# Context, keys, probabilities and values as fp16 pairs, and a later tail, in a one-core decoder layer

**Trace summary.** The page is one execution under the profiler, slowest core; times in us unless marked ns, Lnnn a source line. Parts: engine busy times, 40 slices in busy tenths (PEclk is TensorE's granted clock), DMA queues, the critical chain, the costliest instruction groups (busy, mean ns, idle before and its releaser), DMA issues.

```text
span 2828.4 us, 50158 instructions
## 1 busy us (share of the span) xinstructions
PE 2611.0 (92%) x15249; PEld 1457.6 (52%) x15312; DVE 2009.0 (71%) x3905; ACT 1684.8 (60%) x4214; POOL 1104.8 (39%) x907
## 2 busy tenths in 40 slices
PE   0999999999999999967999999999999999999994
PEld 0455555555555555533555555555555555555552
DVE  6766666666666666633878787878777777778784
ACT  1656555555556665534676666666666666675753
POOL 0334434444444444421434353434343434444442
PEclk9999999999999999988999999999999999999997
DMA  4011111111111111114011010101011111111110
GB/s 173 31 53 59 59 59 59 59 59 52 52 51 59 59 59 59 49 64 160 35 48 53 36 59 30 59 30 59 35 54 37 52 37 52 37 52 37 52 45 15
DMA packets 45028, 155.04 MB, mean 55 GB/s; under 512 B 5312, under 2 KB 6592, under 8 KB 44992
## 3 DMA queue, kind: packets, MB, share of 16 engines
q1 hardware_dynamic: 44992, 154.59, 14.8%
HBM read 104.24 MB, written 50.33 MB: 55 GB/s over the span
## 4 chain that ended last, share of the span: by engine, by line
PE 39%; DMA 4%; issue 4%; POOL 4%; DVE 2%; ACT 1%; SPq 0%; POOLq 0%; DVEq 0%; ACTq 0%
PE bt L1697 7%; PE bk L1610 7%; PE ba L1657 5%; DMA cx<-ctx 4%; PE bt L1647 4%; PE bt L1634 3%; PE bt L1704 2%; POOL rnorm L1122 2%; PE ba L1679 2%; PE bu L1679 2%; PE bq L1602 2%; PE bq L1600 2%; PE bq L1601 2%; PE bt L1728 1%; POOL xs L1116 1%
## 5 line engine op out<-in xcount | busy, mean ns | idle before, releaser
L409 POOL TENSOR_TENSOR prob<-prob,rsum 128x512 f32<-128x512 f32 x256 | 277.1, 1095 | 657.3 <-DVE rsum L580 657.3
L462 ACT ACTIVATE prob<-prob,negmax 128x128 f32<-128x128 f32 x1024 | 396.2, 390 | 34.3 <-DVE negmax L576 33.2
L1105 POOL TENSOR_TENSOR qe<-qe,qinv 128x512 f32<-128x512 f32 x256 | 266.6, 1044 | 257.3 <-DVE qinv L1363 256.8
L1369 DVE TENSOR_REDUCE kneg<-bk 128x1 f32<-128x1024 f32 x128 | 156.1, 1219 | 225.4 <-PE bk L1610 225.4
L1179 ACT COPY kext<-bt 128x512 f32<-128x512 f32 x256 | 147.8, 577 | 202.3 <-PE bt L1647 199.3
L1122 POOL TENSOR_TENSOR rnorm<-ssq,x_minus_half 128x8 f32<-128x8 f32 x32 | 52.8, 1649 | 537.6 <-DVE ssq L1470 537.6
L470 ACT COPY probt<-scores 128x512 f32<-128x512 f32 x256 | 144.5, 591 | 194.2 <-PE scores L830 194.2
L1657 PE MATMUL ba<-kext,cxt 128*128 128x512 f32 x512 | 257.5, 595 | 0.0
L1610 PE MATMUL bk<-cx,x_wk 128*128 128x512 f32 x512 | 248.5, 608 | 8.0 <-ACT kexp L1172 8.0
L1697 PE MATMUL bt<-qet,gm 128*128 128x512 f32 x512 | 233.7, 599 | 0.0
L1184 ACT ACTIVATE qe<-qe,x_scale_q 128x512 f32<-128x512 f32 x256 | 182.2, 724 | 68.4 <-DVE qe L1352 64.4
(11 more groups left out here) (187 smaller groups left out, 6060.8 us busy)
## 6 DMA issues: line engine op xcount, KB each, us to landing
xa<-x SPq DMA_DIRECT2D x32, 512.0 KB, 3.7
xres<-x SPq DMA_DIRECT2D x32, 512.0 KB, 4.7
x_dram<-x SPq DMA_DIRECT2D x32, 512.0 KB, 2.9
xn_dram<-xn_all SPq DMA_DIRECT2D x32, 512.0 KB, 2.6
x_xn<-xn_dram SPq DMA_DIRECT2D x32, 512.0 KB, 3.2
cx<-ctx SPq DMA_DIRECT2D x32, 512.0 KB, 5.0
x_res<-x_dram SPq DMA_DIRECT2D x32, 512.0 KB, 5.7
out<-y SPq DMA_DIRECT2D x32, 512.0 KB, 2.6
```

The costliest lines, as they stand in the source:

```text
L409: nc.gpsimd.tensor_tensor(prob[:, k], prob[:, k], rsum[:, k].unsqueeze(2).to_broadcast([P, NG, P]), ALU.mult).then_inc(s_norm, 1)
L462: last = nc.scalar.activation(prob[:, k, g, :], prob[:, k, g, :], ACT.Exp, bias=negmax[:, k, g:g + 1], accum_out=psums[:, k, g:g + 1])
L1105: nc.gpsimd.tensor_tensor(e, e, qinv[:, r, :].unsqueeze(2).to_broadcast([P, XH, XD]), ALU.mult).then_inc(S["q_norm"], 1)
```

**Timings so far.**

| | before |
|---|---|
| median of 3 runs | 2822.94 us |
| the profiled execution: time, span | 2830.53 us, 2828.4 us |
| granted TensorE clock, mean | 0.983 |
| PE busy, share of the span | 92% |
| DVE, ACT, POOL | 71%, 60%, 39% |
| attention loop: first and last of 32 loads of x | 61.6 and 1138.6 us, so 34.7 us a turn |
| second loop: first and last of 32 loads of the normed rows | 1272.7 and 2710.3 us, so 46.4 us a turn |

**Task.**

```python
x = x + attn(layernorm(x))                 # 32 query heads, 8 key heads, head size 32, causal softmax, Wo
x = x + xattn(layernorm(x), ctx, ctx)      # linear cross attention, 8 heads of 64
x = x + ffn(layernorm(x))                  # int8-valued codes, 1024 -> 512 -> 1024
# xattn, q = layernorm(x) and k = v = ctx as (128 channels, 1024 positions):
qh = softmax(Wq q, over the 64 of a head) * 64**-0.5
kh = softmax(Wk k, over the 1024 positions)
context = kh vh^T                          # vh = Wv v
out = Wo (context^T qh) + bo, then divided by its norm over the channels, times g * sqrt(128)
```

**Patch.** Four products change from float32 to three products of fp16 pairs: keys' projection, keys times context, and in the attention loop probabilities times values. The context is split once, in the attention loop, by its power-of-two maximum, stored to DRAM and loaded as pairs by the second loop, now a turn earlier. The high parts of the probabilities are the copy out of PSUM that ScalarE made before; their low parts are a second read of the same PSUM bank, by VectorE, and a bank is free for the next transpose only after it. In the second loop ScalarE makes the high part of the keys from their copy and GpSimd the low part. The tail of each sequence (the second half of attended, the norms, the second half of the feed-forward) moves into the next turn, with one more turn at the end, and the run orders of all engines are written anew. Parts left out of the diff: names, allocation, setup of the key weights, most of the orders.

```diff
@@ phase_attention @@
 def prob_out(c, k):                                   # ScalarE
-    nc.scalar.copy(probt[:, k, :], scores[:, 2 + k % 2, :]).then_inc(s_pte, 1)
+    nc.scalar.activation(probt[:, 0, k, :], scores[:, 2 + k % 2, :], ACT.Copy, scale=PROB_UP).then_inc(s_phi, 1)
+def ctx_high(b):                                      # ScalarE
+    nc.scalar.activation(cx_all[:, 0:E], cx[:, :], ACT.Identity, scale=cup[:, 0:1]).then_inc(s_chi, 1)
+def prob_low(c, k):                                   # VectorE
+    dve.wait_ge(s_phi, 8 * c + k + 1)
+    nc.vector.scalar_tensor_tensor(probt[:, 1, k, :], scores[:, 2 + k % 2, :], PROB_UP, probt[:, 0, k, :], ALU.mult,
+                                   ALU.subtract).then_inc(s_plo, 1)
+def v_low(i):                                         # VectorE
+    nc.vector.scalar_tensor_tensor(v_next[:, 1, :], scores[:, 0, 256:512], V_DOWN, v_next[:, 0, :], ALU.mult,
+                                   ALU.subtract).then_inc(s_vlo, 1)
+def ctx_max(b):                                       # VectorE, with four operations on one column after it
+    nc.vector.tensor_reduce(cmax[:, :], cx[:, :], AX.X, ALU.max, apply_absolute_value=True).then_inc(s_cmax, 1)
+def ctx_all(b):                                       # GpSimd
+    nc.gpsimd.partition_all_reduce(call[:, :], cmax[:, :], P, MAX).then_inc(s_call, 1)
+def ctx_low(b):                                       # VectorE
+    nc.vector.scalar_tensor_tensor(cx_all[:, E:2 * E], cx[:, :], cup[:, 0:1], cx_all[:, 0:E], ALU.mult,
+                                   ALU.subtract).then_inc(s_clo, 1)
 def transpose_prob(c, k):                             # TensorE
-        pe.wait_ge(s_pte, 8 * c + k - 1)
+        pe.wait_ge(s_plo, 8 * c + k - 1)
 def attend(e, n):                                     # TensorE
-    for j in range(NJ):
-        k = NJ * n + j
-        last = nc.tensor.matmul(acc[2 + n][DH * j:DH * j + DH, :], v[:, k * DH:(k + 1) * DH], probt[:, k, :],
-                                start=True, stop=True)
+    for a, w in ((0, 0), (1, 0), (0, 1)):
+        for j in range(NJ):
+            k = NJ * n + j
+            last = nc.tensor.matmul(acc[2 + n][DH * j:DH * j + DH, :], v[:, a, k * DH:(k + 1) * DH], probt[:, w, k, :],
+                                    start=(a == 0 and w == 0), stop=(w == 1))
@@ phase_rest @@
-    tail = bt
+    tail = [bk[:, h, :] for h in range(2)]
-    run(batches - 1, False, True, True)
-    run(batches, False, False, True)
+    run(batches - 2, False, True, True, True, True)
+    run(batches - 1, False, False, True, True, True)
+    run(batches, False, False, False, True, True)
+    run(batches + 1, False, False, False, False, True)
+def key_low(b, s):                                    # GpSimd
+    nc.gpsimd.tensor_tensor(kxl[:, r, :], kext[:, r, :], kxh[:, r, :], ALU.subtract).then_inc(S["kt_low"], 1)
+def key_high(b, s):                                   # ScalarE, after key_out
+    nc.scalar.copy(kxh[:, s % KRING, :], kext[:, s % KRING, :]).then_inc(S["kt_high"], 1)
+def key_bias(b, j):                                   # VectorE, after key_max
+    nc.vector.tensor_scalar(kbias[:, j:j + 1], kneg[:, j:j + 1], kscale, K_UP, ALU.mult, ALU.add).then_inc(S["k_max"], 1)
 def key_project(b, j):                                # TensorE
     for h in range(2):
-        last = nc.tensor.matmul(bk[:, h, :], wk[:, j * P:(j + 1) * P], cx[:, h * BANK:(h + 1) * BANK],
-                                start=True, stop=True)
+        nc.tensor.matmul(bk[:, h, :], wk_hi[:, cols], cx_hi[:, half], start=True, stop=False)
+        nc.tensor.matmul(bk[:, h, :], wk_lo[:, cols], cx_hi[:, half], start=False, stop=False)
+        last = nc.tensor.matmul(bk[:, h, :], wk_hi[:, cols], cx_lo[:, half], start=False, stop=True)
 def context_transpose(b, g):                          # TensorE, g = 0, 1
-    for s in range(4 * g, 4 * g + 4):
-        last = nc.tensor.transpose(b_kt[:, (s % 4) * P:(s % 4 + 1) * P], cx[:, s * P:(s + 1) * P], id32[:, :])
+    for s in range(NS):
+        last = nc.tensor.transpose(b_kt16[:, s, :], (cx_hi, cx_lo)[g][:, s * P:(s + 1) * P], idh[:, :])
 def key_context(b, s):                                # TensorE
-    nc.tensor.matmul(ba[:, :], cxt[:, s, :], kext[:, s % KRING, :], start=(s == 0), stop=(s == NS - 1))
+    nc.tensor.matmul(ba[:, :], cxt[:, 0, s, :], kxh[:, r, :], start=(s == 0), stop=False)
+    nc.tensor.matmul(ba[:, :], cxt[:, 1, s, :], kxh[:, r, :], start=False, stop=False)
+    pe.wait_ge(S["kt_low"], 8 * b + s + 1)
+    nc.tensor.matmul(ba[:, :], cxt[:, 0, s, :], kxl[:, r, :], start=False, stop=(s == NS - 1))
```

More of the change, by code:

```diff
@@ L37 @@
 V_DOWN = 2.0 ** -20
+PROB_UP = 2.0 ** 14
+C_UP = 2.0 ** 14
+K_UP = 14.0 * float(np.log(2.0))
+CXW = 2 * E + 4
 P_LEAST = 2.0 ** -100
@@ L77, in sem @@
             return ctx.enter_context(nc.semaphore(name))
-        small = sb("x_small", [P, 4])
+        small = sb("x_small", [P, 8])
         wqkv_hi = sb("wqkv_hi", [P, KC, NQKV], FP16)
@@ L97, in phase_attention @@
         prob = sb("prob", [P, 8, NG, P])
-        probt = sb("probt", [P, 8, NG * P])
+        probt = sb("probt", [P, 2, 8, NG * P], FP16)
         stage_o = ([prob[:, 2 * k:2 * k + 2, :, :].rearrange("p a g t -> p (a g t)") for k in range(KC // 2)]
-                   + [probt[:, 2 * k:2 * k + 2, :].rearrange("p a t -> p (a t)") for k in range(KC // 2)])
+                   + [probt[:, k // 2, 4 * (k % 2):4 * (k % 2) + 4, :].rearrange("p a t -> p (a t)").bitcast(FP32)
+                      for k in range(KC // 2)])
         with ExitStack() as stage_ctx:
@@ L138, in _ @@
                     sp.dma_start(dst[:, :], d[src]).then_inc(s_const, 16)
-                for dst, src in (("wk", "xwk_t"), ("bo", "bo"), ("gain", "g")):
+                for dst, src in (("bo", "bo"), ("gain", "g")):
                     sp.dma_start(shared[dst][:, :], d[src]).then_inc(s_vec, 16)
@@ L253, in phase_attention @@
         xres = sb("xres", [P, E])
+        cx = sb("cx_in", [P, E])
+        cx_all = sb("cx_out", [P, CXW], FP16)
+        cdown = cx_all[:, 2 * E:2 * E + 2].bitcast(FP32)
+        kscale = cx_all[:, 2 * E + 2:CXW].bitcast(FP32)
+        cmax = sb("cmax", [P, 1])
+        call = sb("cmax_all", [P, 1])
+        cpow = sb("cpow", [P, 1])
+        cup = sb("cup", [P, 1])
         x1 = sb("x1", [P, E])
@@ L322, in phase_attention @@
         s_x1 = sem("x1_ready")
+        s_cx = sem("ctx_loaded")
+        s_passed_pool = sem("pool_passed")
+        s_cmax = sem("ctx_max")
+        s_call = sem("ctx_max_all")
+        s_cpow = sem("ctx_power")
+        s_cdown = sem("ctx_down")
+        s_cup = sem("ctx_up")
+        s_chi = sem("ctx_high")
+        s_clo = sem("ctx_low")
+        s_cst = sem("ctx_stored")
         s_ord2 = sem("ln2_order")
@@ L522, in run @@
                     exps(c, 2)
+                if back:
+                    at_out(e, 0)
+                if soft:
                     exps(c, 3)
+                    exps(c, 4)
+                    exps(c, 5)
+                    exps(c, 6)
+                    prob_out(c, 0)
+                    prob_out(c, 1)
                 if back:
@@ L541, in run @@
                 if soft:
-                    prob_out(c, 4)
+                    exps(c, 7)
+                    prob_out(c, 5)
+                    v_move(c)
+                    prob_out(c, 6)
+                if post:
+                    xn2_high(g)
                 if front:
@@ L694, in run @@
                     masked_max(c, 2)
+                    masked_max(c, 3)
+                    invert_sums(c, 0)
+                    invert_sums(c, 1)
+                if post:
+                    ln2_statistics(g)
+                if soft:
+                    masked_max(c, 4)
+                    masked_max(c, 5)
+                    invert_sums(c, 2)
+                    masked_max(c, 6)
+                    invert_sums(c, 3)
+                    masked_max(c, 7)
                 if post:
                     ln2_moments(g)
+                if front:
+                    rope_q(i, 0)
+                    rope_q(i, 1)
+                if back:
+                    at_low(e, 0)
                 if soft:
-                    masked_max(c, 3)
+                    prob_low(c, 0)
+                    prob_low(c, 1)
                 if ln:
[L700 to L703, removed]
+                    ctx_max(i + 1)
                 if post:
@@ L706, in run @@
                 if soft:
-                    invert_sums(c, 1)
+                    invert_sums(c, 4)
+                if ln:
+                    ln_statistics(i + 1)
+                    ctx_power(i + 1)
+                if soft:
+                    invert_sums(c, 5)
                 if ln:
                     ln_moments(i + 1)
+                if back:
+                    at_low(e, 1)
                 if soft:
-                    masked_max(c, 5)
-                    masked_max(c, 6)
-                    masked_max(c, 7)
```

(206 more changed lines are left out.)

490 lines of the change are left out of this document (259 added, 231 removed).

**Forecast.** TensorE was taken to bound both loops, with VectorE becoming a second bound in the attention loop. From 2823 us: minus 125 (second loop), plus 10 (drain), plus 48 (attention loop), about 2756 us, range 2685 to 2835.

**Effect.** New time over old: 1.1206, so slower.

The changed kernel takes 3161.38 us, the median of 4 runs (3158.84 to 3166.14), beside 2821.51 us before: the ratio is 1.1206, 95% interval [1.1187, 1.1226].

What follows compares the result with a forecast made beforehand.

Steps and rivals of the forecast that it cites:

- some 0.8 of small operations: Attention loop: the split's small operations, counted as 0.8 us of VectorE's 10 us of added work a turn.
- VectorE as the second bound of the attention loop: Attention loop: VectorE has 33.7 us of work in a 34.7 us turn; turn 36.2 us, 48 us lost over 32.
- 10 us of added work: Attention loop, VectorE a turn: eight low parts at 0.75 us, two context passes, values' low part, small operations.
- The way to a slower kernel that was named: VectorE not kept full in fixed order: attention turn 39.5 us, second loop gains 100, near 2887 us; slower 0.16.
- Second loop, 42.5 us a turn forecast: Second loop: turn falls from 46.4 us by 3.9, times 32, 125 us gained, less about 10 for the drain.
- 3.4 was forecast: Second loop, TensorE: sixteen products a turn at about 0.65 us instead of 0.86 free 3.4 us.
- the earlier load and the later tail take waits away: Second loop: they can remove part of TensorE's idle time of about 2 us a turn.
- the 125 us forecast for this loop: Second loop: gain of 3.9 us a turn, times 32, before about 10 us for the longer drain.
- The longer drain of 10 us: A loss of about 10 us, set against the second loop's gain of 125 us.

**Why the prediction was wrong.**

The forecast was 2756 us in a range of 2685 to 2835, faster; the kernel took 3161.38 us, 12% slower than before.

**The main cause is one GpSimd operation that the sum had no term for.** To split the context into pairs, the change takes its maximum over all 128 partitions by an all-reduce on GpSimd, once a turn of the attention loop. The all-reduce itself takes 0.38 us, but in the turn looked at GpSimd idles 6.24 us ahead of it and 7.47 us behind it, when it goes back to elementwise operations. With a constant written in the place of that maximum, and nothing else altered, the kernel took 2863.03 us and the attention turn fell from 44.9 to 35.4 us: this operation makes 298 of the 340 us lost. With the all-reduce alone put into the kernel before, it took 3231.04 us, its turn up from 34.7 to 47.1 us. With the all-reduce taken twice in a row the time stayed at 3163.94 us, so the cost is the change of kind, twice a turn, and not the reduction. The traces name what is paid for: each such change has a pair of MODIFY_POOL_CONFIG instructions just ahead of its gap, 128 instructions in all with one all-reduce a turn and with two, 4 in the kernel before and with the constant. The Trainium skill, GPSIMD Engine Reference, section Instruction dispatch, says that the first call of a freshly loaded GpSimd kernel pays about 6 us for loading its code, with no instruction in the profile to show for it. The trace agrees ahead of the all-reduce, which starts 6.0 us after its MODIFY_POOL_CONFIG (825.52 to 831.53 us), and it shows 7.5 us for the way back.

**Why GpSimd's idle time became TensorE's.** GpSimd was 39% busy before and looked free. But VectorE reads the maximum in a one-column operation, and takes its operations in sequence: behind that operation stand the low parts of the probabilities, and TensorE may not transpose the next block until a low part has been read from its bank. TensorE waited 7.2 us a turn for it, against 0.8 with the constant, and 1.0 us more for probabilities that GpSimd normalised late. Products behind the gap also ran at the lower clock, which cost about 2.0 us a turn (an estimate from the distances of starts in 13 turns). Together these are 9.4 of the 9.6 us between turns of 46.1 and 36.5 us in the running loop (from the 11th load to the last, called steady turns from here on; in the second loop, from the third load). With the all-reduce alone in the kernel before, where no engine waits for the maximum, the delayed probabilities did it: TensorE waited 136.2 us in 12 turns for them.

**The failed step: the all-reduce of the context's maximum had no term, and so was put at nothing.** The prediction charged the split's small operations, "some 0.8 of small operations", to VectorE and left the one on GpSimd out. The trace before already held a sign: behind the all-reduces of the setup the first elementwise operation stood still for 8.25 us with no wait that the profile shows ("issue"), and it too has a MODIFY_POOL_CONFIG pair ahead of it.

```profile
69.91 0.59 POOL L424 TENSOR_TENSOR rstd<-moments,minus_half 128x1 f32<-128x1 f32 x1 [8.25 <-issue]
L424 POOLq MODIFY_POOL_CONFIG  x2: 11/11/11, 61.7 to 61.7; - x2
```

It was not the only step that failed: without the all-reduce the kernel, at 2863.03 us, would still have been slower than before and outside the range, for the reason told below for the second loop.

**VectorE as the second bound of the attention loop: nearly right, and too costly.** Forecast were 10 us of added work, which make 33.7 us in a turn of 34.7, and a turn of 36.2 us. The 23.7 us that VectorE was taken to work before is its share of 34.7 us; of a steady turn of 36.2 us it is 24.7. With the all-reduce out of the way VectorE is busy 92% of a steady turn of 36.5 us, 33.6 us, so the added work is 8.8 us. TensorE was still busy 98%, so VectorE came close and did not become the bound. The loop lost 20 us (1096.7 against 1077.0 us from first to last load) and not 48. The way to a slower kernel that was named, a VectorE that cannot be kept full in its fixed order at 39.5 us a turn, is near to what happened in its form, but not in its cause: in the changed kernel VectorE was busy only 70% of the time and its fixed order passed the wait on to TensorE, but it waited for the all-reduce, and with the constant the same order kept it 92% busy.

**Second loop, 42.5 us a turn forecast: wrong, 46.2 measured.** Three kinds of product changed in all, two of them in this loop. The faster products are there, three fp16 ones at 0.65 us in the place of a float32 one at 0.86, and TensorE's products take about 3.3 us a turn less (an estimate from the distances of starts), where 3.4 was forecast. What failed is the claim that the earlier load and the later tail take waits away. The context's load did come earlier, but the new order also puts it ahead of the normed rows' load in the one queue of loads, where it had stood behind it; it holds that load back until VectorE has scaled the keys' sums. TensorE waited 36.1 us in 17 turns for those rows, 2.1 us a turn. With the two loads exchanged on top of the constant the turn fell from 46.5 to 44.8 us (steady turns 46.7 and 44.3) and the kernel to 2787.07 us, 1.4% faster than before the change. So the pairs and the later tail can pay, by less than the 125 us forecast for this loop. The 1.8 us between 44.3 and 42.5 us are gaps of TensorE that grew where they were forecast to shrink, from about 2.9 to 4.2 us a turn; their causes were not taken apart. That 2787.07 us lies inside the forecast range is in part luck, since the loop gained less and the attention loop lost less than forecast.

**The longer drain of 10 us** does not show at the end: from the last load of rows to the end it took 111.1 us instead of 118.1. It was the passage from the first loop to the second that grew, from 134.1 to 164.4 us between the last load of x and the first of rows, still 155.7 with the constant; no term stood for that.

**What to carry to other kernels.**

Before an operation of a new kind goes into a loop on GpSimd, look for it in the trace of the setup, with the idle time ahead of it and of the operation that follows: its busy time (here 0.4 us) says nothing of the 13 us a turn that GpSimd stood idle for it. MODIFY_POOL_CONFIG instructions in the list of a line's instructions mark such a place. How to take the maximum without that operation was not tried. A one-column operation that waits for another engine can hold up all that stands behind it in its engine's queue; placing it last, or letting it use the value of a turn before, are ways that were not tried here either. When a load is moved earlier, look at which loads share its queue and at what it waits for.

**What the runs showed of the hardware.**

GpSimd's idle times appear at each change between the all-reduce and elementwise operations, in every turn of the attention loop in the three kernels that have the all-reduce there: in the changed one 6.0 us on average ahead of it (31 times) and 7.2 us behind it (32 times), and in single turns of the three 6.24 and 7.47, 5.94 and 7.51, 6.17 and 7.46 us. Each time a pair of MODIFY_POOL_CONFIG instructions stands ahead of the idle time. Between two all-reduces in a row there is neither pair nor gap. A constant write in the place of the all-reduce brought neither: the next operation came 0.76 us later, and waited for VectorE.

TensorE ran at a lower clock behind the gap that this made. The granted clock was 0.91 on average in the attention loop of the changed kernel (760:1120 us) and 1.00 with the constant. After 7.39 us of idle time, products of 512 columns start 0.42 us apart, which is the pace of the lower of its two levels, 1.2 GHz, and later 0.22 us apart again:

```profile
834.78 0.63 PE L975 MATMUL scores<-wo_hi,at_hi 128*128 128x512 f16 x1
835.20 0.63 PE L975 MATMUL scores<-wo_lo,at_hi 128*128 128x512 f16 x1
...
838.14 0.38 PE L975 MATMUL scores<-wo_hi,at_lo 128*128 128x512 f16 x1
838.36 0.38 PE L975 MATMUL scores<-wo_hi,at_hi 128*128 128x512 f16 x1
```

The eight products that start from 834.78 us on took 3.4 us, to 838.14, where 0.22 us each gives 1.7.
